# Attention with chunk selection and a mixture of experts: the first queries ahead of the last keys, the deviations a block ahead, the experts' second layer in fp32r

## The chip, the cores and the metric

The kernel runs on the 8 NeuronCores of one Trainium2 chip, two dies of four cores (0 to 3 and 4 to 7). Each core computes its own 256 of the 2048 rows of the output and projects the keys and values of all 2048 tokens itself; the cores exchange nothing. The metric is the device time of the slowest core in microseconds.

## The reference

```python
xn = layernorm(x)                                  # 2048 tokens, 512 wide
q, k, v = xn @ Wq.T, xn @ Wk.T, xn @ Wv.T          # 32 heads of 16
q, k = rope(q), rope(k)
kmean = k.reshape(32 chunks, 64).mean()            # gate = q . kmean, future masked, own chunk forced
sel = top4(gate)                                   # each query keeps 4 chunks of keys, and the causal part
p = softmax(where(allowed, q @ k.T / 4, -1e30))
o = rmsnorm(p @ v) * o_norm_weight * sigmoid(xn @ Wg1.T @ Wg2.T)
attn = o @ Wo.T
h = xn @ A[e].T ; y = h @ B[e].T / 64              # 8 experts of rank 64
ffn = y[argmax expert] * max(softmax(xn @ Wr.T + br))
return x + attn + ffn
```

## The kernel before

Each engine's program is written out by hand; the engines are held together by semaphores alone, so the order of every queue is the order of the source. There are two stages.

**Stage A** (to some 139 us) makes keys, values, queries and key means. The tokens come in four blocks of 512. Weights and tokens are split in a high and a low fp32r part and each product is three fp32r matmuls (`project_keys`, L724 in the rows is `v_tile`, L696 is `project_keys`). Ten "units" (`UNITS`, L107) go through one chain: TensorE projects the unit (128 x 512 for keys, 128 x 256 for queries; two halves), VectorE multiplies with cosine and sine (`rotate`, L1375 to L1378), GpSimd adds the products (`rotation_sums`, L1642 and L1643), and then the result is split in three bf16 parts: `high` on ScalarE (L1110), `residual` on GpSimd (L480), `middle` on ScalarE (L1115), `lowest` on GpSimd (L470, ends in `lo_done`). The parts go to DRAM (`store_parts`, L551) and come back replicated in the layout that the scores need (`load_queries` L584, `load_stack` L539). A unit is written (1, g, n) for the keys of heads 16g to 16g+15 and block n, and (0, g, 0) for the queries of those heads. Units 0 to 5 are the keys of blocks 0 to 2; the last four are, in this order, keys of half 0 and block 3 (unit 6), queries of half 0 (unit 7), keys of half 1 and block 3 (unit 8), queries of half 1 (unit 9).

The key sums of a half (`key_sums`, VectorE) are turned and ordered by small matmuls (`turn_means` L856, `order_means` L863), split in three parts (`split_means`), stored (`store_means` L567) and loaded back (`load_means` L575). `first_gates` (L748) multiplies queries and key means of the first eight heads; it waits for both loads. `spread` (L660) brings the inverse deviations of a block of tokens to a row that `fold` multiplies into the rotation table. `gate_factor` (L876) makes the output gate; it waits for `ld_gate` at 32, which counts two loads: wg2 (early) and wa, the experts' first weights, whose place in SBUF is that of Wq, so that wa can be loaded only when the last query projection is done (`proj_done` at NU).

All DMAs are issued by one queue, SyncE's. It takes its instructions in order, and a wait holds all that is behind it.

**The passage to stage B**: `expert` (L933) is the experts' first layer, 12 fp32r matmuls for each of two tiles of 128 queries; `turn_hidden` (L940) transposes; `expert_output` (L948) is the second layer, in plain fp32, two tiles by four steps, each step one matmul of 128 x 512 that the trace holds as two instructions. Between the steps stand the pieces of the score maxima of heads 0 and 1 (`piece`, L810 and L815 on TensorE, L1502 on VectorE), two PSUM banks in turn.

**Stage B** is a loop over 32 heads on TensorE, ScalarE and VectorE: `scores` (L833), exponentials, `values` (L848). It begins with the first `scores`, and nothing in it is altered.

## Time and profile before

| | us |
|---|---|
| runs shown, median of 2 (lowest, highest) | 321.27 (320.22, 322.32) |
| the profiled execution | 319.61 |
| its span on core 3, the slowest | 317.8 |
| spans of the 8 cores | 313.5 to 317.8 |
| TensorE busy on core 3 | 299.1 |
| GpSimd busy on core 3 | 105.3 |
| first gates begin, core 3 | 129.47 |
| experts' first layer begins, core 3 | 139.88 |
| stage B begins (first scores), core 3 | 159.34 |

The span runs from the first to the last instruction of a core; 319.61 us is the whole execution, 1.8 us more. Times below are on core 3, counted from the start of its span.

### The profile page before, as it was taken

To read this page: it belongs to the slowest core of one execution; us is meant where nothing else is said; L and a number is where in the kernel's file an instruction comes from. 1 tells how busy PE (TensorE), PEld (TensorE's weight loads), DVE (VectorE), ACT (ScalarE), POOL (GpSimd) and SP (SyncE) were. 2 spreads that over 40 slices of the span, in tenths; PEclk is the share of its full clock that TensorE was granted. 3 is DMA by queue.
4 is the path that set the end of the run, shared out by engine and by line. 5 is a ranking of instruction groups with operands and counts; after the bars stand their busy time and mean duration, and the time that the engine had idled before them with its cause. 6 is when DMAs were issued, how large, how long until landed. Compare 5 with 4: busy or idle time off the path is not lost.

```text
span 317.8 us, 9344 instructions; the slowest of 8 cores (313.5 to 317.8 us)
## 1 busy us (share of the span) xinstructions
PE 299.1 (94%) x3874; PEld 217.2 (68%) x3874; DVE 227.3 (72%) x600; ACT 181.3 (57%) x265; POOL 105.3 (33%) x86
## 2 busy tenths in 40 slices
PE   8599999999999969799989999999999999999975
PEld 7268788888867657575356677667766776677744
DVE  0778979867574352735488998989899898977443
ACT  1504372243213267314168878888888888888860
POOL 0005396790768983420020270304030040311120
PEclk9989989989999979799999999999999999999999
DMA  6998860896030967999913323423333343222001
GB/s 132 302 284 243 266 237 2 153 379 194 2 98 26 210 161 111 263 173 186 239 58 103 83 71 103 100 72 87 103 101 79 76 101 105 79 74 54 2 0 68
DMA packets 28777, 41.13 MB, mean 129 GB/s; under 512 B 7600, under 2 KB 18608, under 8 KB 28096
## 3 DMA queue, kind: packets, MB, share of 16 engines
q1 hardware_dynamic: 28736, 40.54, 50.1%
q8 instruction: 31, 0.51, 0.7%
q14 instruction: 10, 0.08, 0.1%
HBM read 32.83 MB, written 7.70 MB: 128 GB/s over the span
## 4 chain that ended last, share of the span: by engine, by line
PE 55%; POOL 6%; issue 4%; DMA 4%; SPq 2%; DVE 2%; ACT 1%; POOLq 0%; DVEq 0%
PE ps L833 13%; PE ps L848 13%; PE ps L810 13%; PE ps L724 3%; PE ps L948 3%; POOL arena L480 2%; DMA m_parts<-kmp 2%; DMA qstack<-q_parts 2%; PE ps L933 2%; PE ps L1013 2%; PE ps L793 2%; POOL arena L1643 1%; PE ps L784 1%; POOL arena L470 1%; SPq L575 1%
## 5 line engine op out<-in xcount | busy, mean ns | idle before, releaser
L1502 DVE TENSOR_REDUCE arena<-ps 128x1 f32<-128x512 f32 x160 | 104.8, 686 | 21.2 <-PE ps L815 17.4
L1222 ACT ACTIVATE arena<-ps 128x1024 f32<-128x1024 f32 (+1 forms) x96 | 88.0, 918 | 14.6 <-PE ps L833 10.7
L810 PE MATMUL ps<-kstack,qstack 127*32 127x512 bf16 x640 | 73.8, 385 | 0.7 <-DVE arena L1502 0.4
L848 PE MATMUL ps<-arena,vall 128*17 128x256 f32 (+3 forms) x1024 | 64.0, 306 | 0.1
L833 PE MATMUL ps<-qstack,kstack 128*32 128x256 bf16 (+4 forms) x896 | 52.5, 253 | 0.0
L833 PEld LDWEIGHTS ps<-qstack,kstack 128*32 128x32 bf16 (+1 forms) x896 | 38.2, 97 | 12.1 <-issue 6.3
L848 PEld LDWEIGHTS ps<-arena,vall 128*17 128x17 f32 x1024 | 36.2, 96 | 6.7 <-ACT arena L1222 0.8
L487 POOL TENSOR_SCALAR maskq<-arena 128x256 bf16<-128x256 f32 x7 | 7.5, 1069 | 97.0 <-DVE arena L1495 97.0
L810 PEld LDWEIGHTS ps<-kstack,qstack 127*32 127x32 bf16 x640 | 24.1, 94 | 21.4 <-DVE arena L1502 17.9
L1110 ACT CAST arena<-arena 128x1024 bf16<-128x1024 f32 (+1 forms) x10 | 9.6, 960 | 40.0 <-POOL arena L1643 40.0
L724 PE MATMUL ps<-wh,xh 128*128 128x512 f32 x64 | 28.0, 437 | 0.2 <-DVE arena L1317 0.2
L724 PE MATMUL ps<-wl,xh 128*128 128x512 f32 x64 | 26.7, 417 | 0.0
L724 PE MATMUL ps<-wh,xl 128*128 128x512 f32 x64 | 26.6, 416 | 0.0
L815 PE MATMUL ps<-tri_sb,idb 128*32 128x64 bf16 x256 | 25.4, 193 | 0.0
L696 PE MATMUL ps<-xh,wh 128*128 128x512 f32 x56 | 23.3, 416 | 0.3 <-DVE kstack L1378 0.3
L696 PE MATMUL ps<-xl,wh 128*128 128x512 f32 x56 | 22.6, 403 | 0.0
L696 PE MATMUL ps<-xh,wl 128*128 128x512 f32 x56 | 22.5, 402 | 0.0
L1197 ACT COPY qstack<-ps 32x512 bf16<-32x512 bf16 (+1 forms) x32 | 17.6, 551 | 7.0 <-PE ps L784 6.1
L1384 DVE TENSOR_REDUCE ksum<-arena 128x16 f32<-128x1024 f32 x8 | 9.8, 1220 | 15.5 <-POOL arena L1643 15.5
L470 POOL TENSOR_TENSOR arena<-arena 128x1024 bf16<-128x1024 f32 (+1 forms) x9 | 19.1, 2121 | 2.7 <-ACT arena L1115 2.3
L1102 ACT ACTIVATE vall<-ps,arena 128x512 f32<-128x512 f32 x16 | 11.3, 712 | 13.7 <-PE ps L724 11.7
L480 POOL TENSOR_TENSOR arena<-arena 128x1024 f32<-128x1024 f32 (+1 forms) x9 | 18.4, 2042 | 1.9 <-ACT arena L1110 1.4
(169 smaller groups left out, 517.6 us busy)
## 6 DMA issues: line engine op xcount, KB each, us to landing
k_parts<-arena SPq DMA_DIRECT2D x16, 384.0 KB, 6.4
kstack<-k_parts SPq DMA_DIRECT2D x32, 192.0 KB, 3.3
kstack<-k_parts SPq DMA_DIRECT2D x32, 128.0 KB, 3.1
qstack<-x SPq DMA_DIRECT2D x3, 1024.0 KB, 12.0
arena<-rope SPq DMA_DIRECT2D x4, 512.0 KB, 12.0
qstack<-xt SPq DMA_DIRECT2D x2, 1024.0 KB, 10.7
kstack<-k_parts SPq DMA_DIRECT2D x32, 64.0 KB, 3.0
qstack<-q_parts SPq DMA_DIRECT2D x12, 128.0 KB, 4.3
```

Source lines behind the costliest of these rows:

```text
L470: ops.tensor_tensor(parts[:, v % 4, :, 2, 0:wd], rot[:, v % 4, :, 0:wd], parts[:, v % 4, :, 1, 0:wd], ALU.subtract).then_inc(lo_done, 1)
L480: ops.tensor_tensor(rot[:, v % 4, :, 0:wd], rot[:, v % 4, :, 0:wd], parts[:, v % 4, :, 0, 0:wd], ALU.subtract).then_inc(res_done, 1)
L696: mm = pe.matmul(pbank(u, half), a[:, 0, k, m * P:(m + 1) * P], b[:, n % 2, k, :], start=(k == 0 and a is wh and b is xh), stop=(k == KT - ...
L724: mm = pe.matmul(ps[:, V_BANKS[t % len(V_BANKS)], :], a[:, n % 2, k, at:at + P], b[:, 1, k, :], start=(k == 0 and a is xh and b is wh), st ...
L810: mm = pe.matmul(o, qstack[0:P - 1, h, q0:q0 + 32], kstack[0:P - 1, h % RING, key:key + BW], start=True, stop=(r > 0), tile_position=(0, at))
L815: mm = pe.matmul(o[:, 0:CH], idb[:, at:at + 32], tri_sb[:], start=False, stop=True, tile_position=(0, at))
L833: mm = pe.matmul(dst[r:r + wide, at:at + q1 - q0], kstack[:, h % RING, j * P + r:j * P + r + wide], qstack[:, h, q0:q1], start=True, stop= ...
L848: mm = pe.matmul(PV[32 * r:32 * r + VW, q0:q1], v4[:, h, j, :], prob[:, i % PROBS, at:at + q1 - q0], start=(j in PV_FIRST), stop=(j in PV_ ...
L1102: nc.scalar.activation(v4[:, :, t, 0:HD], ps[:, V_BANKS[t % len(V_BANKS)], :].rearrange("p (h d) -> p h d", h=NH), ACT.Copy, scale=rstd[:, ...
L1197: nc.scalar.copy(qstack[KR:P, h:heads[-1] + 1:2, :], MISCB[KR:P, 0:NQ * len(heads)].rearrange("p (h c) -> p h c", c=NQ)).then_inc(misc_rea ...
L1222: nc.scalar.activation(prob[:, i % PROBS, 0:WIDTH[g]], s2_pair(i)[:, 0:WIDTH[g]], ACT.Exp, scale=float(HD) ** -0.5).then_inc(exp_done, 1)
L1502: nc.vector.tensor_reduce(mxp[:, h % 2, n:n + 1], S1[i % 2], AX.X, ALU.max).then_inc(s1_read, 1)
```

## The change

1. The order of the last four units becomes: queries of half 0 (unit 6), keys of half 0 and block 3 (unit 7), keys of half 1 and block 3 (unit 8), queries of half 1 (unit 9). Unit 6 is split by VectorE instead of GpSimd (`residual` and `lowest`), and the semaphores of the splitting are now one for each of four buffers, so that a unit may finish ahead of an earlier one.
2. On SyncE's queue the first queries are stored and loaded first, then come the keys of unit 7, the means of half 0, then wa, the first two stacks, and the means of half 1 behind the stacks.
3. On TensorE `gate_factor` moves ahead of `v_tile(11)`, `first_gates(0)` ahead of `v_tile(12)`, the turning of the means of half 1 behind `v_tile(13)` and their ordering behind `v_tile(15)`.
4. `spread(2)` and `spread(3)` come one block earlier, with other PSUM banks for the values.
5. The experts' second layer becomes three fp32r matmuls a step: ScalarE and GpSimd split wb, ScalarE and VectorE split the hidden values (`hidden`, `hidden_low`).

```diff
@@ units
-UNITS = [(1, g, n) for n in range(NB - 1) for g in range(2)] + [(1, 0, NB - 1), (0, 0, 0), (1, 1, NB - 1), (0, 1, 0)]
+UNITS = [(1, g, n) for n in range(NB - 1) for g in range(2)] + [(0, 0, 0), (1, 0, NB - 1), (1, 1, NB - 1), (0, 1, 0)]
-V_BANKS = (0, 1, 6)
+V_BANKS = (0, 1, 6, 0, 6, 0, 1, 6, 0, 1, 6, 0, 1, 6, 0, 1)
-FOLDS_BEFORE_V = (1, 2, 4, 4)
+FOLDS_BEFORE_V = (1, 3, 4, 4)
@@ sync
+            store_parts(6)
+
+            sp.wait_ge(ln_step, 3 * NB)
+            load_queries(0)
+            store_parts(7)
+            store_means(0)
+            load_means(0)
             sp.wait_ge(proj_done, NU)
             sp.dma_start(wa_sb, wa).then_inc(ld_gate, 16)
-            store_parts(6)
-            store_means(0)
-            store_parts(7)
-            load_means(0)
-
-            sp.wait_ge(ln_step, 3 * NB)
-            load_queries(0)
 
             sp.wait_ge(rot_done, NU)
-            sp.dma_start(kstack[KR:P, :, :], krows.unsqueeze(1).broadcast_to((NCH, RING, S))).then_inc(ld_rows, 16)
             for s, n in slot_uses(1, 0):
                 sp.wait_ge(st_part[s], 32 * n)
             load_stack(0)
+            load_stack(1)
+            store_parts(8)
+            store_parts(9)
+            sp.dma_start(kstack[KR:P, :, :], krows.unsqueeze(1).broadcast_to((NCH, RING, S))).then_inc(ld_rows, 16)
             sp.wait_ge(st_part[2], 64)
             sp.wait_ge(st_part[3], 64)
             sp.dma_start(wb_sb, wb).then_inc(ld_wb, 16)
-            load_stack(1)
-            store_means(1)
-            store_parts(8)
-            store_parts(9)
             load_stack(2)
             load_stack(3)
+            store_means(1)
             load_means(1)
@@ tensor
-            project_keys(6, 0)
-            project_keys(6, 1)
+            for half in range(2):
+                project_queries(6, half)
             low_rank()
-            project_queries(7)
-            project_keys(8, 0)
-            project_keys(8, 1)
+            for u in (7, 8):
+                project_keys(u, 0)
+                project_keys(u, 1)
+            project_queries(9, 0)
             turn_means(0)
-            project_queries(9)
+            project_queries(9, 1)
             order_means(0)
             v_tile(8)
             turn_logits()
             v_tile(9)
-            turn_means(1)
             v_tile(10)
-            order_means(1)
+            gate_factor()
             v_tile(11)
-            gate_factor()
-            v_tile(12)
             first_gates_ready()
             first_gates(0)
+            v_tile(12)
             v_tile(13)
+            turn_means(1)
             v_tile(14)
             first_gates(1)
             v_tile(15)
+            order_means(1)
@@ expert_output
-                    pe.wait_ge(hm_done, t + 1)
-                    pe.wait_ge(ld_wb, 16)
-                mm = pe.matmul(ps[:, 4 + t, :], hm[:, k, t * P:(t + 1) * P], wb_sb[:, k, :], start=(k == 0), stop=(k == KT - 1))
+                    pe.wait_ge(hm_split, t + 1)
+                    pe.wait_ge(wb_split, 2)
+                for a, b in ((hmh, wbh), (hml, wbh), (hmh, wbl)):
+                    mm = pe.matmul(ps[:, 4 + t, :], a[:, k, t * P:(t + 1) * P], b[:, k, :], start=(k == 0 and a is hmh and b is wbh),
+                                   stop=(k == KT - 1 and b is wbl))
@@ scalar, behind the last v_copy
+            act.wait_ge(ld_wb, 16)
+            for i in range(2):
+                nc.scalar.copy(wbh[:, 2 * i:2 * i + 2, :], wb_sb[:, 2 * i:2 * i + 2, :]).then_inc(wb_high, 1)
@@ vector
+            rotate(6)
+            key_sums(5)
+            residual(nc.vector, dve, 6)
+            lowest(nc.vector, dve, 6)
+            rotate(7)
+            key_sums(7)
+            def hidden_low(t):
+
+                dve.wait_ge(hm_high, t + 1)
+                nc.vector.tensor_tensor(hml[:, :, t * P:(t + 1) * P], ps[:, 4 + t, :].rearrange("p (k c) -> p k c", k=KT),
+                                        hmh[:, :, t * P:(t + 1) * P].bitcast(F32), ALU.subtract).then_inc(hm_split, 1)
             for n in range(NP_):
                 piece(0, n)
+                if n in (1, 2):
+                    hidden_low(n - 1)
@@ gpsimd
+            rotation_sums(6)
             lowest(nc.gpsimd, pool, 4)
-            rotation_sums(6)
             residual(nc.gpsimd, pool, 5)
             lowest(nc.gpsimd, pool, 5)
             rotation_sums(7)
-            residual(nc.gpsimd, pool, 6)
             residual(nc.gpsimd, pool, 7)
-            lowest(nc.gpsimd, pool, 6)
+            rotation_sums(8)
             lowest(nc.gpsimd, pool, 7)
-            rotation_sums(8)
+            residual(nc.gpsimd, pool, 8)
             rotation_sums(9)
-            residual(nc.gpsimd, pool, 8)
             lowest(nc.gpsimd, pool, 8)
+            for i in range(2):
+                pool.wait_ge(wb_high, i + 1)
+                nc.gpsimd.tensor_tensor(wbl[:, 2 * i:2 * i + 2, :], wb_sb[:, 2 * i:2 * i + 2, :], wbh[:, 2 * i:2 * i + 2, :].bitcast(F32),
+                                        ALU.subtract).then_inc(wb_split, 1)
```

What the edits do to three queues, from the point where unit 5 has been stored. In the rows `arena` is the work area in SBUF, and `lo_done_2` is the semaphore of the split buffer 2. First SyncE's queue before (k_parts is the store of unit 6, q_parts of unit 7):

```order
L588 DMA arena<-wa 128x2048 [waits proj_done]
L551 DMA k_parts<-arena 128x3x512 [waits lo_done]
L551 DMA k_parts<-arena 128x3x512
L567 DMA m_parts<-kmp 128x192 [waits km_step]
L551 DMA q_parts<-arena 128x3x256 [waits lo_done]
L551 DMA q_parts<-arena 128x3x256
L575 DMA mstack<-m_parts 16x16x32 [waits st_km0]
L575 DMA mstack<-m_parts 16x16x32 x5
L584 DMA qstack<-q_parts 16x16x256 [waits st_part3,ln_step]
L584 DMA qstack<-q_parts 16x16x256 x5
```

and the same queue now (q_parts is unit 6, k_parts unit 7):

```order
L558 DMA q_parts<-arena 128x3x256 [waits lo_done_2]
L558 DMA q_parts<-arena 128x3x256
L591 DMA qstack<-q_parts 16x16x256 [waits st_part2,ln_step]
L591 DMA qstack<-q_parts 16x16x256 x5
L558 DMA k_parts<-arena 128x3x512 [waits lo_done_3]
L558 DMA k_parts<-arena 128x3x512
L574 DMA m_parts<-kmp 128x192 [waits km_step]
L582 DMA mstack<-m_parts 16x16x32 [waits st_km0]
L582 DMA mstack<-m_parts 16x16x32 x5
L602 DMA arena<-wa 128x2048 [waits proj_done]
```

The load of wa has moved from the head of this stretch to its end, behind two round trips through DRAM. TensorE before, around `gate_factor` (L876, between the last matmuls of `v_tile(11)` and the first of `v_tile(12)`):

```order
L724 MATMUL ps<-wh,xh 128x512
L724 MATMUL ps<-wl,xh 128x512
L724 MATMUL ps<-wh,xl 128x512
L876 MATMUL ps<-lr,arena 128x256 [waits ld_gate,proj_read]
L876 MATMUL ps<-lr,arena 128x256 x3
L724 MATMUL ps<-wh,xh 128x512 [waits v_read]
```

and now (L884, between `v_tile(10)` and `v_tile(11)`):

```order
L732 MATMUL ps<-wh,xh 128x512
L732 MATMUL ps<-wl,xh 128x512
L732 MATMUL ps<-wh,xl 128x512
L884 MATMUL ps<-lr,arena 128x256 [waits ld_gate,proj_read]
L884 MATMUL ps<-lr,arena 128x256 x3
L732 MATMUL ps<-wh,xh 128x512 [waits v_read]
```

The rows read alike: the wait on `ld_gate` is unchanged, and stands one value tile earlier. GpSimd now, from the sums of unit 6 to the `lowest` of unit 7 (L1671 and L1672 are the sums, L487 `residual`, L478 `lowest`):

```order
L1671 TENSOR_TENSOR arena<-kstack 128x256 [waits lo_done_2,proj_read]
L1672 TENSOR_TENSOR arena<-kstack 128x256
L478 TENSOR_TENSOR arena<-arena 128x2x512 [waits mid_done_0]
L487 TENSOR_TENSOR arena<-arena 128x1024 [waits ks_done,hi_done_1]
L478 TENSOR_TENSOR arena<-arena 128x2x512 [waits mid_done_1]
L1671 TENSOR_TENSOR arena<-kstack 128x512 [waits lo_done_3,proj_read]
L1672 TENSOR_TENSOR arena<-kstack 128x512
L487 TENSOR_TENSOR arena<-arena 128x1024 [waits ks_done,hi_done_3]
L1671 TENSOR_TENSOR arena<-kstack 128x512 [waits lo_done_0,proj_read]
L1672 TENSOR_TENSOR arena<-kstack 128x512
L478 TENSOR_TENSOR arena<-arena 128x2x512 [waits mid_done_3]
```

The `residual` and `lowest` of unit 6 (buffer 2) are gone from this queue, and the sums of units 6 and 8 stand ahead of a `lowest`.

## Rows read from the trace of the kernel before

**Rows 1.** The page, busy time of core 3: busy us, share of the span, instructions.

```profile
PE 299.1 (94%) x3874; PEld 217.2 (68%) x3874; DVE 227.3 (72%) x600; ACT 181.3 (57%) x265; POOL 105.3 (33%) x86
```

**Rows 2.** Waits of TensorE, 90 to 135 us: total us, times, longest us.

```profile
PE ps L856 <- DVE arena L1326: 3.4, 1, 3.4
...
PE ps L748 <- DMA qstack<-q_parts: 2.4, 1, 2.4
```

**Rows 3.** Timeline of TensorE, 104 to 140 us: start us, us, instructions.

```profile
104.31 0.50 PE L724 MATMUL ps<-wh,xh 128*128 128x512 f32 x1
...
122.09 1.99 PE L876 MATMUL ps<-lr,arena 16*128 16x256 f32 x8
...
124.01 0.50 PE L724 MATMUL ps<-wh,xh 128*128 128x512 f32 x1
...
129.47 0.37 PE L748 MATMUL ps<-mstack,qstack 96*128 96x32 bf16 x8 [2.44 <-DMA qstack<-q_parts]
...
137.06 0.48 PE L724 MATMUL ps<-wh,xh 128*128 128x512 f32 x1
...
139.88 0.39 PE L933 MATMUL ps<-xh,wh 128*128 128x512 f32 x1
```

**Rows 4.** Windows: stretch, us, busy of each engine, granted TensorE clock, DMA, GB/s.

```profile
113.90:117.30 3.40, 3.35 (x9) 2.67 (x10) 2.75 (x7) 2.02 (x4) 2.24 (x2) 0.51 0.55 147
```

**Rows 5.** Timeline of SyncE's queue, 103 to 162 us: start us, us, DMA issues.

```profile
103.85 0.35 SPq L588 DMA_DIRECT2D arena<-wa  x1
...
108.71 0.89 SPq L551 DMA_DIRECT2D k_parts<-arena  x2
...
109.64 0.88 SPq L567 DMA_DIRECT2D m_parts<-kmp  x1
...
116.22 3.84 SPq L575 DMA_DIRECT2D mstack<-m_parts  x6
...
120.19 3.74 SPq L584 DMA_DIRECT2D qstack<-q_parts  x6
...
161.63 0.56 SPq L539 DMA_DIRECT2D kstack<-k_parts  x1
```

**Rows 6.** DMA issues of core 3: count, KB each, us from issue to landing.

```profile
arena<-wa SPq DMA_DIRECT2D x1, 1024.0 KB, 8.2
...
arena<-wb SPq DMA_DIRECT2D x1, 1024.0 KB, 9.7
...
q_parts<-arena SPq DMA_DIRECT2D x2, 192.0 KB, 5.1
...
m_parts<-kmp SPq DMA_DIRECT2D x1, 48.0 KB, 6.6
```

**Rows 7.** The same of core 7, 98 to 112 us.

```profile
arena<-wa SPq DMA_DIRECT2D x1, 1024.0 KB, 6.0
...
m_parts<-kmp SPq DMA_DIRECT2D x1, 48.0 KB, 3.3
```

**Rows 8.** Groups of GpSimd, 78 to 119 us: count, busy us, mean ns, idle before.

```profile
L480 POOL TENSOR_TENSOR arena<-arena 128x1024 f32<-128x1024 f32 x4 | 8.6, 2142 | 1.4 <-ACT arena L1110 1.4
...
L1642 POOL TENSOR_TENSOR arena<-kstack 128x512 f32<-128x512 f32 x4 | 5.2, 1288 | 11.4 <-DVE kstack L1378 11.4
...
L1642 POOL TENSOR_TENSOR arena<-kstack 128x256 f32<-128x256 f32 x2 | 1.5, 727 | 0.0
```

**Rows 9.** Timeline of TensorE, 148 to 160 us: second layer and first scores.

```profile
148.91 1.13 PE L948 MATMUL ps<-arena 128*128 128x512 f32 x2
...
150.30 1.13 PE L948 MATMUL ps<-arena 128*128 128x512 f32 x2
...
159.34 0.29 PE L833 MATMUL ps<-qstack,kstack 128*32 128x256 bf16 x4
```

**Rows 10.** Timeline of VectorE: the same four subtractions beside GpSimd, and alone.

```profile
47.76 6.39 DVE L1358 TENSOR_TENSOR xl<-qstack,xh 128x512 fp32r<-128x512 f32 x4
...
73.22 2.50 DVE L1358 TENSOR_TENSOR xl<-qstack,xh 128x512 fp32r<-128x512 f32 x4 [0.93 <-ACT xh L1081]
```

More of the change, by code:

```diff
@@ L92, with v_reads_before @@
 PV_LAST = {14, 15, 12, 11}
-V_BANKS = (0, 1, 6)
+V_BANKS = (0, 1, 6, 0, 6, 0, 1, 6, 0, 1, 6, 0, 1, 6, 0, 1)
+def v_reads_before(t):
+    return max((i + 1 for i in range(t) if V_BANKS[i] == V_BANKS[t]), default=0)
 W_MEAN = (6, 0)
@@ L173, in s1_at @@
     return S1_USES.index((h, n))
-MISC_USES = [("low rank", 0), ("km turned", 0), ("km ordered", 0), ("logits", 0), ("km turned", 1), ("km ordered", 1), ("gates", 0), ("gates", 1), ("masks", 0),
+MISC_USES = [("low rank", 0), ("km turned", 0), ("km ordered", 0), ("logits", 0), ("gates", 0), ("km turned", 1), ("gates", 1), ("km ordered", 1), ("masks", 0),
              ("max", 0)]
@@ L1186, in _ @@
                                      ACT.Sigmoid).then_inc(sig_done, 1)
-            for t in range(12, ST):
-                v_copy(t)
+            v_copy(12)
+            v_copy(13)
+            turned_means(1)
+            v_copy(14)
+            v_copy(15)
+            act.wait_ge(ld_wb, 16)
+            for i in range(2):
+                nc.scalar.copy(wbh[:, 2 * i:2 * i + 2, :], wb_sb[:, 2 * i:2 * i + 2, :]).then_inc(wb_high, 1)
             def first_mask_rows():
@@ L1414, in _ @@
             rotate(2)
+            fold(2)
             rotate(3)
@@ L1532, in _ @@
                     masked(nc.vector, dve, 0)
-            dve.wait_ge(lo_done, NU)
+                    route_weight()
+            split_means(1)
+            for s in range(4):
+                dve.wait_ge(lo_done[s], len(range(s, NU, 4)))
             dve.sem_inc(b_init, 1)
```

123 lines of the change are left out of this document (60 added, 63 removed).

## The prediction, made blind

> **What bounds the kernel now.** I read the page's busy times first: TensorE is busy for 299.1 of 317.8 us [rows 1], so time is lost only where TensorE waits or runs slowly. The waits of TensorE between 90 and 135 us show two that matter [rows 2]: 3.4 us at `turn_means(1)`, and 2.4 us at the first gates, which wait for the queries' load. The windows show a price behind the first: from 113.9 to 117.3 the granted clock was 0.51, the 1.2 GHz level, after TensorE had stood still for 3.4 us; 3.4 us at 0.51 cost 3.4 x 0.49 = 1.7 us [rows 4]. The second wait comes from a chain that SyncE's timeline shows [rows 5]: the keys of unit 6 are stored at 108.71 (when GpSimd has finished them), the means at 109.64, they have landed at 116.22, the means' loads are issued until 120.19, the queries' after them, and the gates begin at 129.47 [rows 3]. From the experts' first layer at 139.88 [rows 3], which I call X, TensorE has no wait on stage A: to the end of the span are 317.8 - 139.88 = 177.9 us, and whatever moves X moves the end.
>
> So two questions set the forecast: when does TensorE reach X now, and how long is it from X to the first scores at 159.34 [rows 9]?
>
> **The waits that go.** GpSimd loses the splitting of a query unit, `turn_means(1)` stands two tiles later, and the queries are loaded before anything else. Both waits of rows 2 lose their cause. TensorE's own work up to `v_tile(8)` is the same in another order (queries for keys; `spread` costs the same wherever it stands, and the tiles behind it find their banks read), so the tile begins at 104.31 [rows 3] less 0.4 for a small wait on ScalarE that goes: 103.9. Three value tiles of 2.8 to 2.9 (137.06 to 139.88 [rows 3]) and the turned logits, some 0.4, bring it to `gate_factor` at 113.0.
>
> **The wait that comes.** `gate_factor` still waits for wa. Before, wa was issued at 103.85 [rows 5] and took 8.2 us [rows 6], 10 us ahead of its use at 122.09 [rows 3]. Now it stands behind the first queries, unit 7 and the means, each with a round trip. I follow the queue.
> - *GpSimd until `lowest(7)`.* An operation on 128 x 1024 takes 2.1 us, a pair of sums 2.5, a pair for queries 1.4 [rows 8]. Before, it finished unit 6 at 108.7 [rows 5] after sums of three key units and one query unit, three and a half residuals (the half of the query unit counts 1.1) and three lowests. Now four key sums, one query sum, three of each: 2.5 - 1.1 = 1.4 us more. It begins some 1.4 us earlier, as the first rotation no longer stands behind a fold of 1.2, and my walk through its waits (for ScalarE's casts and the key sums) gives 4.7 us in place of 5.7. So `lowest(7)` ends at 108.7 + 1.4 - 1.4 - 1.0 = 107.7. I keep 106.5 to 109.2.
> - *The queries.* `lowest(5)` ends ahead of that by sums, residual, sums and lowest, 2.5 + 2.1 + 2.5 + 2.1, and 1.6 of waits: at 96.9. The store of unit 5 takes 0.9 to issue, the second half of the queries' goes out 1.1 later, it lands after 5.1 [rows 6], and six loads take 3.7 to issue [rows 5]: 96.9 + 0.9 + 1.1 + 5.1 + 3.7 = 107.7. The two conditions meet, and the queue is free for unit 7 at 107.7.
> - *Means, then wa.* Store of unit 7 0.9, means landed 6.6 later [rows 6], their six loads 3.95 (116.22 to 120.19 [rows 5]): wa is issued at 119.2 and lands at 127.4. TensorE has stood still since 113.0, for 14.4 us, and ScalarE stands at the same wait with the split of the normalised queries and `v_copy(11)` behind it. On TensorE two gates, five value tiles, `turn_means(1)` and the experts are behind it.
>
> How long wa takes with loads behind it is not certain: 8.2 us where nothing followed for 5 us, 9.7 for wb, as large, with a stack loaded behind it [rows 6]. The Trainium skill (DMA: Bandwidth & Descriptors, Queues, rings and completion order) says that descriptors of one ring are consumed in ring order, by which what is issued behind wa does not hold it: 8.2, landing at 127.4. By the row of wb it is 128.9. I take 8.2, and keep 6.0 [rows 7] and 9.7 as ends; for the means 3.3 [rows 7] below, and 6.6 above.
>
> **From there to X.** `gate_factor` takes 1.9 (122.09 to 124.01 [rows 3]), five value tiles 14.2, two gates, the turn and the ordering of the means 1.3 by their pitches: 17.4. For the restart I take the slow stretch of rows 4 again, 1.7. No pause of 14 us is in this stretch; 0 is the lower end, twice as much the upper. X = 127.4 + 17.4 + 1.7 = 146.5, against 139.88: **+6.6 us**. ScalarE's run behind the wait (two casts, two table loads, sigmoids, `v_copy(12)` and (13)) ends just under 1 us ahead of `first_gates(1)`; if it is later, X is later by as much.
>
> **VectorE beside GpSimd.** `residual(6)` and `lowest(6)` read two SBUF tensors while GpSimd works. Four such subtractions took 6.39 us beside GpSimd and 2.50 without [rows 10], so each costs up to 1 us more, and GpSimd loses some too. The Trainium skill (SBUF — State Buffer, Who interferes with whom) has such an operation and a reading GpSimd exclude each other for a whole instruction. By the row `lowest(7)` is 0 to 1 us later, by the page as much as 2.1 (one GpSimd operation). I leave it out of the sum, within the 109.2 above.
>
> **The second layer.** Two steps in fp32 are 1.39 apart (148.91, 150.30 [rows 9]) with a piece between; the step itself is 1.06 of it. Three fp32r matmuls at 2.82 / 12 = 0.235 are 0.70. Eight steps: 8 x 0.36 = 2.9 us at most. What is added lies elsewhere: the split of wb is two casts of 1.05 on ScalarE and two subtractions of 2.4 on GpSimd, ready at about X + 6.4, and used at X + 9.0 (148.91 - 139.88); if that cover of 2.6 us is gone, each us late is a us. VectorE's two `hidden_low` of 0.7 stand between pieces; the first step needs the first of them, ready at X + 9.0 as well. With VectorE filled, the second piece bank is read later, and `max_rows(0)` waits for the maxima. Walking through: eight steps 5.6, six pieces 2.6, `max_rows` 0.45, waits 0.2, so the first scores at X + 9.0 + 8.8 = X + 17.8, against X + 19.5. **-1.7 us**; the ends are 0 and -2.9.
>
> **The sum.** +6.6 - 1.7 = +4.9 us on the profiled execution of 319.6: 324.5. That execution lies 1.7 under the median of the runs shown, 321.3, so 326.2 beside it. About 2% (6.4 us) is what a measurement of this kernel can tell from no change; the forecast is slower, but within it.
>
> **The rivals.**
> - *Short round trips: not slower.* Core 7's means landed in 3.3 and its wa in 6.0 [rows 7], 5.5 us less together than core 3's 14.8. If all cores see such times, wa lands at 121.9, X is 141.0 and the time 326.2 - 5.5 = 320.7. It decides when wa lands by 122.5. For it: fewer stores are in flight behind the means now. Against: cores of one die load together, and the slowest of eight counts.
> - *wa does not bind, the means' load does.* The change would do just what its words say if wa landed before 117. Then the first gates wait for the means: loads issued until 119.2, landed 3.3 later (a small transfer [rows 7]), 122.5; from the gates to X 12.6 and 1.7 for the clock: 136.8, -3.1 - 1.7 = -4.8: 316.5. Against it stands the queue's order alone, where wa is the last.
> - *Stage B waits as well.* The means of half 1 are now ordered after `v_tile(15)`, so SyncE stands at them until X + 1.6; landing 6.6, six loads 4, six of queries 3.7, the four constants and wo 2.3: X + 18.2. The stack of head 4, issued before at 161.63 [rows 5], 2.3 us after the first scores, is free to go at X + 20, behind wo's 8 us transfer, and is wanted at about X + 26. It is just in time; if the means take 10 us as a landing among other traffic, TensorE waits 3 to 4 us: 330.
> - *Everything a little longer.* wa 9.7, `lowest(7)` at 109.2, twice the slow stretch: 1.5 + 1.5 + 1.7 more, 331.
>
> **How the numbers follow.** Forecast 0.60 (its own range 323 to 329), short round trips 0.15, wa does not bind 0.05, stage B too 0.12, everything longer 0.08. The range of 320 to 331.5 leaves out the second rival, part of the first and the far end. Slower by over 2%, over 327.7, takes the last two and 0.11 of the forecast: 0.31. Faster by over 2% would need less than 314.9, below the second rival's 316.5: 0.03. Within: 0.66.
>
> **What would show it.** The waits of TensorE should have one of 12 to 16 us at `gate_factor` (L884), none over 1 us at the first gates or the turned means; SyncE's timeline should issue wa near 119; the windows behind it should have 3 to 4 us at half the granted clock; X near 146.5, first scores 17.8 later, and from there the same 158.5 as now. If `gate_factor` does not wait, or wa is issued before 112, the forecast is wrong in its main term; if the first scores come 19 us behind X, the second layer's term is; if a wait on a stack stands in the first heads, the third rival holds.

## The result and the profile after

| | before | after |
|---|---|---|
| runs, median (lowest, highest), us | 321.67 (319.12, 323.38), 10 runs | 330.39 (328.30, 345.15), 11 runs |
| ratio, 95% interval | | 1.0274 [1.0213, 1.0335] |
| span of the slowest core, us | 317.8 | 327.7 |
| spans of the 8 cores | 313.5 to 317.8 | 321.5 to 327.7 |

The kernel became slower, by 8.7 us and by more than 2%. In some runs the cores of a die have a lower granted clock, as in the one of 345.15 us, and the ratios here and below leave out such runs, though the profiles of two experiments ("late loads behind stack 5" and "Wo by itself") come from slower ones. On the page of after, on core 1, TensorE has as much to do as in [rows 1] (299.2 us busy against 299.1), and the span is 9.9 us longer. The first of these rows is the page's busy time, then come the line of TensorE by slices and the one of its granted clock:

```profile
PE 299.2 (91%) x3882; PEld 220.1 (67%) x3882; DVE 233.4 (71%) x604; ACT 183.3 (56%) x267; POOL 106.7 (33%) x86
...
PE   8599999999998902999998999999999999999975
...
PEclk9989989989999975599999999999999999999999
```

Two slices of 8.2 us are almost empty (the 15th and 16th), and the clock is at half in the second of them and in the one behind it. The waits of TensorE between 20 and 170 us (us in total, times, longest) name the cause:

```profile
PE ps L884 <- DMA arena<-wa: 15.2, 1, 15.2
PE ps L864 <- DVE ksum L1401: 0.9, 1, 0.9
```

Both waits of [rows 2] are gone: the turning of half 1, which cost 3.4 us, does not wait, and neither do the first gates (L756). The 0.9 us at L864 are another wait, that of half 0 for its key sums, at 102.38 (2.0 us on core 4). In place of the two of [rows 2] stands one of 15.2 us (11.4 to 15.2 on the eight cores). TensorE's timeline, to be held against [rows 3, 9]:

```profile
129.10 3.75 PE L884 MATMUL ps<-lr,arena 16*128 16x256 f32 x8 [15.20 <-DMA arena<-wa]
132.78 0.79 PE L732 MATMUL ps<-wh,xh 128*128 128x512 f32 x1
...
138.07 0.44 PE L756 MATMUL ps<-mstack,qstack 96*128 96x32 bf16 x8
...
150.67 0.50 PE L943 MATMUL ps<-xh,wh 128*128 128x512 f32 x1
...
159.87 0.50 PE L959 MATMUL ps<-wh,xh 128*128 128x512 f32 x1
160.20 0.39 PE L959 MATMUL ps<-wh,xl 128*128 128x512 f32 x1
160.43 0.40 PE L959 MATMUL ps<-wl,xh 128*128 128x512 f32 x1
...
161.09 0.50 PE L959 MATMUL ps<-wh,xh 128*128 128x512 f32 x1
...
169.00 0.29 PE L841 MATMUL ps<-qstack,kstack 128*32 128x256 bf16 x4
```

`gate_factor` takes 3.75 us where it took 1.99. The windows behind the wait say why (the number ahead of the last two is the granted clock); against [rows 4] there are three stretches and not one:

```profile
129.00:133.00 4.00, 3.90 (x9) 2.69 (x10) 1.27 (x2) 1.03 (x1) 0.00 (x0) 0.50 1.13 188
133.00:137.00 4.00, 4.00 (x10) 3.13 (x11) 0.00 (x0) 0.00 (x0) 0.00 (x0) 0.50 1.03 153
137.00:141.00 4.00, 4.00 (x22) 2.96 (x22) 2.25 (x21) 2.68 (x3) 0.11 (x1) 0.80 1.13 241
```

SyncE's timeline, which answers to [rows 5], shows the queue in front of wa:

```profile
105.78 3.83 SPq L591 DMA_DIRECT2D qstack<-q_parts  x6
109.66 2.93 SPq L558 DMA_DIRECT2D k_parts<-arena  x2
112.64 0.53 SPq L574 DMA_DIRECT2D m_parts<-kmp  x1
116.82 3.75 SPq L582 DMA_DIRECT2D mstack<-m_parts  x6
120.61 0.44 SPq L602 DMA_DIRECT2D arena<-wa  x1
```

wa is issued at 120.61, where it was issued at 103.85, and lands after 8.4 us. The store of unit 7 begins when two things are done: `lowest(7)` on GpSimd, at 109.43 (107.29 and 2.14), and the issue of the queries' loads, at 109.61 (105.78 and 3.83). Both come 1.7 to 1.9 us later than the forecast 107.7, since both follow from `lowest(5)`. GpSimd's timeline, and VectorE's operations that stand beside it:

```profile
79.66 1.67 POOL L1671 TENSOR_TENSOR arena<-kstack 128x512 f32<-128x512 f32 x1 [6.10 <-DVE kstack L1395]
81.29 1.73 POOL L1672 TENSOR_TENSOR arena<-kstack 128x512 f32<-128x512 f32 x1
...
90.61 2.14 POOL L478 TENSOR_TENSOR arena<-arena 128x1024 bf16<-128x1024 f32 x1
92.71 2.59 POOL L487 TENSOR_TENSOR arena<-arena 128x1024 f32<-128x1024 f32 x1
96.45 2.16 POOL L478 TENSOR_TENSOR arena<-arena 128x1024 bf16<-128x1024 f32 x1 [1.16 <-ACT arena L1127]
...
107.29 2.14 POOL L478 TENSOR_TENSOR arena<-arena 128x1024 bf16<-128x1024 f32 x1
```

```profile
79.50 2.38 DVE L1375 TENSOR_TENSOR xl<-qstack,xh 128x512 fp32r<-128x512 f32 x2
...
91.33 1.97 DVE L487 TENSOR_TENSOR arena<-arena 128x512 f32<-128x512 f32 x1 [0.83 <-ACT arena L1122]
93.98 1.87 DVE L478 TENSOR_TENSOR arena<-arena 128x512 bf16<-128x512 f32 x1 [0.69 <-ACT arena L1127]
```

By these rows the time went as follows, on the slowest core of each profile.

| point | forecast | measured | new part |
|---|---|---|---|
| TensorE reaches `gate_factor` | 113.0 | 113.9 | |
| wa issued | 119.2 | 120.6 | |
| `gate_factor` starts | 127.4 | 129.1 | +1.7 |
| X, the experts' first layer | 146.5 | 150.7 | +2.5 |
| first scores | X + 17.8 | X + 18.3 | +0.5 |
| from there to the end | 158.5 | 158.7 | +0.2 |

The last column adds up to 4.9 us, which with the forecast 4.9 makes the 9.9 between the spans, but for rounding.

### The profile page after: what moved, and what is told of

It reads as the page before. It is cut to its first block, busy times and chain, and to the rows that moved or that the text cites. A ratio compares the mean times of both kernels' runs of the same rounds, so it can differ in the third digit from the quotient of the medians.

```text
span 327.7 us, 9359 instructions; the slowest of 8 cores (321.5 to 327.7 us)
## 1 busy us (share of the span) xinstructions
PE 299.2 (91%) x3882; PEld 220.1 (67%) x3882; DVE 233.4 (71%) x604; ACT 183.3 (56%) x267; POOL 106.7 (33%) x86
## 4 chain that ended last, share of the span: by engine, by line
PE 72%; DVE 8%; DMA 8%; POOL 5%; SPq 4%; issue 3%; ACT 1%; POOLq 0%; DVEq 0%
PE ps L841 13%; PE ps L856 13%; PE ps L818 12%; PE ps L732 11%; PE ps L703 5%; DMA arena<-wa 3%; PE ps L689 2%; PE ps L959 2%; DMA vall<-wqkv 2%; PE ps L655 2%; PE ps L943 2%; DMA q_parts<-arena 2%; PE ps L1025 2%; PE ps L801 2%; POOL arena L487 1%
## 5 line engine op out<-in xcount | busy, mean ns | idle before, releaser
L1520 DVE TENSOR_REDUCE arena<-ps 128x1 f32<-128x512 f32 x160 | 104.8, 686 | 19.3 <-PE ps L823 16.6
L818 PE MATMUL ps<-kstack,qstack 127*32 127x512 bf16 x640 | 73.8, 385 | 0.7 <-DVE arena L1520 0.4
L818 PEld LDWEIGHTS ps<-kstack,qstack 127*32 127x32 bf16 x640 | 24.2, 94 | 19.4 <-DVE arena L1520 15.9
L487 POOL TENSOR_TENSOR arena<-arena 128x1024 f32<-128x1024 f32 x8 | 17.5, 2197 | 2.8 <-DVE ksum L1401 2.8
L478 POOL TENSOR_TENSOR arena<-arena 128x1024 bf16<-128x1024 f32 x8 | 17.5, 2199 | 1.2 <-ACT arena L1127 1.2
L884 PE MATMUL ps<-lr,arena 16*128 16x256 f32 x8 | 3.7, 642 | 15.2 <-DMA arena<-wa 15.2
```

What stands on the lines that cost most here:

```text
L478: ops.tensor_tensor(parts[:, v % 4, :, 2, 0:wd], rot[:, v % 4, :, 0:wd], parts[:, v % 4, :, 1, 0:wd], ALU.subtract).then_inc(lo_done[v % 4 ...
L487: ops.tensor_tensor(rot[:, v % 4, :, 0:wd], rot[:, v % 4, :, 0:wd], parts[:, v % 4, :, 0, 0:wd], ALU.subtract).then_inc(res_done[v % 4], 1)
L818: mm = pe.matmul(o, qstack[0:P - 1, h, q0:q0 + 32], kstack[0:P - 1, h % RING, key:key + BW], start=True, stop=(r > 0), tile_position=(0, at))
L1520: nc.vector.tensor_reduce(mxp[:, h % 2, n:n + 1], S1[i % 2], AX.X, ALU.max).then_inc(s1_read, 1)
```

## The experiments

Theory: the place of wa in SyncE's queue makes the wait, the wait makes the slow stretch, and both together are the loss. Its rivals were that another load (the means', a stack's) would bind just as late, that the slow stretch belongs to the transfers and not to the pause, and that the second layer is part of the loss. Each kernel is compared with the kernel before on its own chip, since the time of that one lay between 318.1 and 322.5 us on the chips used. The summary first:

| experiment | ratio, 95% interval | wait at `gate_factor`, us |
|---|---|---|
| wa ahead of the first queries | 1.0057 [1.0008, 1.0107] | none |
| wa ahead of the means' loads | 1.0139 [1.0080, 1.0197] | 4.2 to 8.9 |
| before, wa late | 1.0472 [1.0417, 1.0528] | 5.4 to 12.2 |
| the wait filled | 1.0223 [1.0146, 1.0301] | filled |
| a tile restarts | 1.0237 [1.0118, 1.0355] | 10.9 to 14.3 |
| second layer alone | 0.9952 [0.9911, 0.9993] | none |
| wa first, gates later | 1.0111 [1.0068, 1.0155] | none |
| the same, wb earlier | 0.9998 [0.9954, 1.0042], again 0.9983 [0.9948, 1.0018] | none |
| late loads behind stack 5 | 0.9933 [0.9894, 0.9971] | none |
| second layer alone, late loads | 1.0128 [1.0079, 1.0178] | none |
| Wo by itself | 0.9840 [0.9789, 0.9890] | none |

### wa ahead of the first queries

```diff
             store_parts(6)
 
+            sp.wait_ge(proj_done, NU)
+            sp.dma_start(wa_sb, wa).then_inc(ld_gate, 16)
             sp.wait_ge(ln_step, 3 * NB)
             load_queries(0)
             store_parts(7)
             store_means(0)
             load_means(0)
-            sp.wait_ge(proj_done, NU)
-            sp.dma_start(wa_sb, wa).then_inc(ld_gate, 16)
```

> The changed kernel with one edit: SyncE waits for the last projection and issues wa ahead of load_queries(0). Theory 1 (the place of wa in the queue is the cause): wa is issued near 103.5, TensorE waits less than 1 us at gate_factor, and the wait that is left is one of 3 to 6 us at the first gates, for the loads of the means (issued until 120.6, landed 2.8 later, against TensorE's arrival near 118). The first layer of the experts begins at 137 to 140 instead of 150.7 on core 1, and the time falls by 10 to 13 us, to 317 to 320. Theory 2 (the new order of units and the splitting are what is slow, and any load would be waited for): a wait of 10 us or more comes back at the first gates or at another load, and the time stays above 326.

Most of the loss goes: 1.0274 becomes 1.0057, and the intervals are apart. That is 7 us and not the 10 to 13 expected. TensorE does not stand at `gate_factor`. But the change still gains nothing, as the next two loads of the same queue come due. The waits of TensorE on core 0, the slowest, 95 to 200 us:

```profile
PE ps L756 <- DMA mstack<-m_parts: 5.4, 1, 5.4
PE ps L818 <- issue: 2.9, 1, 2.9
```

The first gates wait for the means, and after them the clock is at 0.50 for some 4 us. The second wait stands ahead of the first piece (L818), which needs the mask rows that ScalarE copies (L1209, from 145.75 to 146.75). ScalarE does that copy behind its casts of wb, and its timeline shows it standing for wb, which was issued at 129.04 and took 14.7 us. Before the change nothing but the second layer itself waited for wb; part 5, which splits it on ScalarE ahead of the mask rows, gives that load an earlier reader.

```profile
143.74 1.99 ACT L1205 CAST wh<-arena 128x1024 fp32r<-128x1024 f32 x2 [5.99 <-DMA arena<-wb]
```

### wa ahead of the means' loads

```diff
             store_means(0)
+            sp.wait_ge(proj_done, NU)
+            sp.dma_start(wa_sb, wa).then_inc(ld_gate, 16)
             load_means(0)
-            sp.wait_ge(proj_done, NU)
-            sp.dma_start(wa_sb, wa).then_inc(ld_gate, 16)
```

> The changed kernel with wa issued between store_means(0) and load_means(0), a place in the middle: near 113 instead of 120.6. Theory 1 (each us that wa is issued later is a us of TensorE's wait): wa lands near 121.5, the wait at gate_factor is 7 to 9 us, and the means' loads land behind it, ahead of the first gates, so there is no second wait. The time lies 5 to 7 us under the changed kernel's, a ratio to before near 1.005. Theory 2 (the wait is not wa's alone): the wait at gate_factor stays above 12 us or a second one above 3 us follows.

The place in between gives a time in between, though 1.0139 and the expected 1.005 are apart, and its interval overlaps that of the kernel with wa first. On core 7, the slowest, wa is issued at 111.59, 9.0 us earlier than in after, but it takes 12.1 us to land, with the stores of unit 7 and of the means issued just ahead of it, so the wait shrinks only to 8.6:

```profile
123.87 3.74 PE L884 MATMUL ps<-lr,arena 16*128 16x256 f32 x8 [8.59 <-DMA arena<-wa]
```

The slow stretch stays as long as behind 15 us: `gate_factor` again takes 3.7 us, on every core, also on core 2, where the pause is only 4.2 us.

### The kernel before, with wa late

```diff
             load_queries(0)
+            sp.wait_ge(proj_done, NU)
+            sp.dma_start(wa_sb, wa).then_inc(ld_gate, 16)
```

(with the same two lines taken away at the head of this stretch of the queue)

> The kernel before with one edit: wa is issued behind load_queries(0) instead of ahead of the store of unit 6. Nothing else of the change is in it. Theory 1 (the place of wa is enough to lose the time): wa is issued near 124 and lands near 132, TensorE waits some 9 to 10 us at gate_factor, which stands at 122.1, the first gates wait for nothing then, a slow stretch of 8 us follows, and the time rises by 8 to 11 us, a ratio of 1.025 to 1.035. Theory 2 (the order of units, splitting and gates is the cause, and wa only shows it): the time rises by less than 4 us.

The one DMA, moved alone, makes the kernel before 4.7% slower, more than expected and more than the whole change. Core 2, the slowest:

```profile
115.01 0.38 PE L856 MATMUL ps<-idf,ksum 128*32 128x128 f32 x2 [3.43 <-DVE arena L1326]
...
135.47 3.75 PE L876 MATMUL ps<-lr,arena 16*128 16x256 f32 x8 [12.21 <-DMA arena<-wa]
```

Here the old wait of 3.4 us at the turned means stays and the new one is added, so the slow clock is paid twice. The change as a whole is thus the sum of a large loss and of gains that it does make.

### The wait filled with matmuls

```diff
                 pe.wait_ge(proj_read, NU)
+                for _ in range(60):
+                    pe.matmul(ps[:, 5, 0:P], mean_sb, mean_sb, start=True, stop=True)
                 pe.wait_ge(ld_gate, 32)
```

> The changed kernel with 60 matmuls of 128 x 128 added on a free PSUM bank ahead of gate_factor's wait for wa, so that TensorE works while it waits; they compute nothing that is used. Theory 1 (the slow stretch of 8 to 9 us behind the wait, at half the granted clock, comes from standing still, and costs some 4 us): the granted clock stays near 1.0 behind gate_factor, from there to the first gates TensorE takes 4.8 us instead of 9.0, and the time falls by 3.5 to 4.5 us if the matmuls end before wa lands. Theory 2 (gate_factor's matmuls or the DMA traffic slow TensorE there, whatever came before): the stretch stays near 9 us and the time does not fall.

TensorE's timeline on core 3, then the windows there:

```profile
115.24 13.56 PE L883 MATMUL ps<-maskq 128*128 128x128 f32 x120
128.73 1.99 PE L886 MATMUL ps<-lr,arena 16*128 16x256 f32 x8
133.51 0.37 PE L756 MATMUL ps<-mstack,qstack 96*128 96x32 bf16 x8
```

```profile
128.70:133.00 4.30, 4.30 (x19) 3.38 (x19) 0.00 (x0) 0.00 (x0) 0.00 (x0) 1.00 1.11 217
```

The transfers go on as before (share 1.11 and 217 GB/s, where after had 1.03 to 1.13), and the clock is at 1.00: the slow stretch belongs to the pause and not to the traffic. From `gate_factor` to the first gates it takes 4.8 us in place of 9.0, so that the restart costs 4.2 us on the slowest core, and 3.2 to 4.2 on the eight. The ratios of the two kernels (1.0223 and 1.0274) have intervals that overlap, and the time fell by 1.6 us by the ratios and not by the 3.5 to 4.5 expected: on core 3 the 60 matmuls still run when wa lands, at 125.1 (issued at 118.61, 6.5 us), and hold `gate_factor` until 128.73. It is the profile that shows the cost of the restart; the times do not.

### A value tile restarts TensorE

```diff
             v_tile(10)
-            gate_factor()
+            pe.wait_ge(ld_gate, 32)
             v_tile(11)
+            gate_factor()
```

> The changed kernel with the wait for wa ahead of v_tile(11) and gate_factor behind that tile: the same pause, but a value tile (128 rows by 128 columns of weights, fp32r) restarts TensorE instead of the output gate's fp32 matmuls of 16 rows. Theory 1 (the gate's matmuls keep the granted clock low for longer): the slow stretch is 3 to 4 us instead of 8 to 9, and the time falls by 2 to 2.5 us. Theory 2 (the length of the pause sets the length of the slow stretch, 14 us against 3.4): the slow stretch stays at 8 us or more, and the time is that of the changed kernel.

The work between the pause and the first gates is the same, in another order. Core 0:

```profile
122.72 0.79 PE L732 MATMUL ps<-wh,xh 128*128 128x512 f32 x1 [12.06 <-DMA arena<-wa]
127.98 1.99 PE L884 MATMUL ps<-lr,arena 16*128 16x256 f32 x8
129.91 0.37 PE L756 MATMUL ps<-mstack,qstack 96*128 96x32 bf16 x8
```

It takes 7.2 us here, 6.2 to 7.5 on the eight cores, against 8.0 to 9.0 in after and 4.8 without a pause. So 1.5 to 1.8 us of the 2.5 between the forecast 1.7 and the measured 4.2 hang on what TensorE restarts with. It is what `gate_factor` itself loses at half the clock (3.75 us for 1.99). The tiles stay slow about as long in both: 5.4 us on core 3 here, and in after from the first tile at 132.78 until past 138. So neither theory holds as it stands: the slow stretch is shorter than in after, but longer than the 3 to 4 us expected, and the times (two runs) do not tell the two kernels apart. The matmuls of `gate_factor` differ from those of a tile in two things, 16 rows of weights for 128 and plain fp32 for fp32r; which of the two matters was not tested.

### The second layer alone

The kernel before with part 5 of the change only (the splits of wb and of the hidden values, three fp32r matmuls a step).

> The kernel before with part 5 alone: the experts' second layer in three fp32r matmuls a step, with its splits. Theory 1 (the part gains what the changed kernel's trace shows between the start of the first layer and the first scores, 18.3 instead of 19.5 us): the time falls by 1.0 to 1.7 us, and TensorE does not wait for wb's split. Theory 2 (the added splits on ScalarE, GpSimd and VectorE cost what TensorE gains): the time stays within 0.5 us.

It gains 1.5 us by the ratio, with an interval that reaches from 0.2 to 2.8. From the experts' first layer to the first scores it takes 18.2 us (137.61 to 155.81 on core 2), where [rows 3, 9] give 19.5. The second layer is a gain, and by the profile, 1.3 us, it is smaller than 1.7.

### wa first, the first gates later

```diff
             v_tile(11)
-            first_gates_ready()
-            first_gates(0)
             v_tile(12)
             v_tile(13)
-            turn_means(1)
+            first_gates_ready()
+            first_gates(0)
             v_tile(14)
-            first_gates(1)
+            turn_means(1)
             v_tile(15)
+            first_gates(1)
             order_means(1)
```

> The kernel of the first experiment (wa ahead of the queries' loads) with the first gates moved behind v_tile(13) and the second behind v_tile(15). Theory 1 (the wait of 5 to 6 us at the first gates and the slow stretch behind it are all that kept that kernel from gaining): TensorE waits less than 1 us at the first gates, and the experts' first layer begins near 130 to 132. What is late next is wb: issued near 129, landed 10 to 15 us later, against a need of its split at 139, so TensorE waits some 5 to 9 us behind the first layer, and the time is 313 to 318. Theory 2 (something else keeps the passage back): the first layer still begins after 135.

The wait for the means falls to 1.0 us at most, and X comes 8 to 13 us earlier than the 139.88 of [rows 3], at 126.5 to 132.2. None of it arrives at the end: the time is 1.1% above that of before, where 313 to 318 us were expected. The gain is waited away at the piece behind ScalarE's split of wb, and a slow stretch follows (clock 0.50 from 146.9 to 150 on core 7), so that from X to the first scores it takes 28.1 us on core 7 in place of 18.3:

```profile
146.89 0.62 PE L818 MATMUL ps<-kstack,qstack 127*32 127x512 bf16 x4 [8.19 <-ACT qstack L1209]
```

### The same, with wb ahead of the stacks

```diff
+            sp.wait_ge(st_part[2], 64)
+            sp.wait_ge(st_part[3], 64)
+            sp.dma_start(wb_sb, wb).then_inc(ld_wb, 16)
             load_stack(0)
```

(wb goes from behind the stores of units 8 and 9 to here, the rows of chunk numbers from there to between the first two stacks, and GpSimd splits wb ahead of `masked(1)`)

> The same with wb issued ahead of the first stacks, right behind the loads of the means, and its split on GpSimd ahead of the masks of heads 4 to 7. Theory 1 (wb was the next late load): wb lands near 130 to 132, TensorE has no wait over 1.5 us between the first value tile of block 2 and the first scores, the first scores come near 148 to 150, and the time is 308 to 311, 2.5 to 3.5% under the kernel before. Theory 2 (the loads as a whole are the bound, some 3.4 MB between 120 and 137 us): a stack or the rows of chunk numbers are late instead, and the time stays at 313 or more.

The first scores now stand at 146.0 to 151.2, 8 us and more ahead of [rows 9], and still the time is that of before, 318.2 us, where 308 to 311 were expected. From the first scores to the end it takes 160.1 to 165.9 us where it took 158.5. The third rival of the prediction has come true, in a kernel where the passage is fast enough for it. Core 0:

```profile
165.21 0.62 PE L818 MATMUL ps<-kstack,qstack 127*32 127x512 bf16 x4 [5.12 <-DMA kstack<-k_parts]
```

SyncE's timeline there: the first part of head 4's stack is issued at 153.86, behind five loads that nothing needs so soon, one of them of 1 MB.

```profile
151.48 0.40 SPq L626 DMA_DIRECT2D arena<-xq  x1
...
153.38 0.43 SPq L628 DMA_DIRECT2D arena<-wo  x1
153.86 36.38 SPq L546 DMA_DIRECT2D kstack<-k_parts  x21
```

### The late loads behind head 5's stack

```diff
-            sp.dma_start(xres, xqr).then_inc(ld_res, 16)
-            for dst, src in ((sel_sb, sel), (means_sb, means), (onorm_sb, onorm), (wo_sb, wo)):
-                sp.dma_start(dst, src).then_inc(ld_b, 16)
...
                 load_stack(h + RING)
+                if h == 1:
+                    sp.dma_start(xres, xqr).then_inc(ld_res, 16)
+                    for dst, src in ((sel_sb, sel), (means_sb, means), (onorm_sb, onorm), (wo_sb, wo)):
+                        sp.dma_start(dst, src).then_inc(ld_b, 16)
```

> Kernel e7 with the five loads that no engine needs before the third batch of masks (queries' rows for the residual 512 KB, three small constants, Wo 1 MB) issued behind head 5's stack instead of ahead of head 4's. In e7 TensorE waits 1.4 to 6.9 us (5.1 on the slowest core) at a piece of head 4 for its stack, whose issue begins at 153.86 when head 0's scores are done, right behind those loads; its six first transfers take up to 8.9 us to land, against a median of 3.1 to 3.3 for the later ones. Theory 1 (the stack is late because its bytes stand behind 1.5 MB of loads on the same queues): the wait falls to under 1.5 us on every core, from the first scores to the end it takes about 159 us instead of 164, and the time is 313 to 315.5 us, 0.985 to 0.992 of the kernel before. Rival (the stack is late because it waits for its buffer, which head 0 gives back only when its scores are done, and issue of nine transfers takes 5.4 us): the wait stays at 3 to 5 us and the time at 317 to 318.5. Second rival: GpSimd, which waits for the residual's rows ahead of its next masks, gets late and gives the gain back at head 8: time 316 to 318, with a wait of TensorE for the masks in the profile.

The wait for the stack falls to 0.2 to 2.5 us (in the kernel before this one it was 1.4 to 6.9), not under 1.5 on every core as expected. The ratio is 0.9933, just above the 0.992 expected; its interval overlaps that of the kernel before this one. What is missing is a new wait that no theory had: TensorE waits at head 4 for `ld_b`, which counts Wo together with the small constants that TensorE does need. On core 7 it costs the wait and then a slow stretch, first the timeline, then the windows:

```profile
176.73 0.38 PE L841 MATMUL ps<-qstack,kstack 128*32 128x256 bf16 x4 [4.48 <-DMA arena<-wo]
```

```profile
175.00:180.00 5.00, 3.03 (x49) 1.99 (x53) 0.77 (x2) 1.02 (x1) 0.00 (x0) 0.68 0.30 84
```

### The second layer alone, with the same late loads

The edit of the last experiment on the kernel with part 5 alone.

> The kernel before with part 5 only (as e3) and, as in e8, the five late loads behind head 5's stack. Before shows no wait for a stack at head 4. If such a load costs only where a wait ends on it, the time is that of e3: 316.5 to 317.5, ratio 0.993 to 0.997. If the 1.5 MB slow the stage's other work by themselves (ring, SBUF ports), it falls another us or more, below 0.992.

Both expectations missed: 1.0128 against 0.9952 for part 5 alone. The same shared semaphore now makes a wait here, without a late stack that pays for it. Waits of TensorE on core 0, the slowest:

```profile
PE ps L860 <- DVE arena L1336: 3.4, 1, 3.4
PE ps L837 <- DMA arena<-wo: 2.8, 1, 2.8
```

The wait ends at 180.76, and the window from 182 to 184 us is at a clock of 0.50. These two account for some 4.5 of the 5.6 us between the ratios. On this core another 1.1 us are lost ahead of stage B, where it takes 19.3 us from X to the first scores in place of 18.2, at a clock of 0.81 to 0.83 from 139.8 to 150 though TensorE is busy throughout; cores 4 to 7 do not show it. Cores 3 and 7, which do not wait for Wo, take 160.3 and 160.1 us from the first scores to the end, the others 162.3 to 166.0. So Wo's wait goes with the loss, but it is not all of it: core 4, the longest, waits 2.1 us for Wo, and 1.3 for a stack and 3.0 for VectorE behind it. No run took Wo's wait alone out of this kernel.

### Wo by itself

```diff
                 load_stack(h + RING)
                 if h == 1:
-                    sp.dma_start(xres, xqr).then_inc(ld_res, 16)
-                    for dst, src in ((sel_sb, sel), (means_sb, means), (onorm_sb, onorm), (wo_sb, wo)):
+                    for dst, src in ((sel_sb, sel), (means_sb, means), (onorm_sb, onorm)):
                         sp.dma_start(dst, src).then_inc(ld_b, 16)
+                    sp.dma_start(xres, xqr).then_inc(ld_res, 16)
+                if h == 2:
+                    sp.dma_start(wo_sb, wo).then_inc(ld_wo, 16)
```

(the readers of the constants now wait for `ld_b` at three loads, and only the split of Wo for `ld_wo`)

> Kernel e8 with Wo on a semaphore of its own, issued behind head 6's stack, and the three constants ahead of the residual's rows. In e8 the stack came within 2.5 us, but TensorE then stood 0.7 to 4.5 us at the head of head 4's scores (L841) for Wo, whose semaphore it shares with the small constants that it does need there. Theory 1 (only that shared semaphore made the new wait): no wait for a load over 1.5 us in stage B except the stack's, and 0.5 to 1 per cent below e8's ratio of 0.993: 0.980 to 0.990 of the kernel before. Rival (GpSimd's split of Wo or the masks behind it get late, as Wo lands 5 us later): a wait of TensorE for the masks (L792) appears at head 8 and the ratio stays at 0.990 to 0.997.

> Kernel e7 once more, beside e12 and on the same chip, as chips differ by over one per cent in the time of the kernel before (318.1 and 322.5 us in two sessions). If the ratio is what carries over, it is 0.9954 to 1.0042 again, and e12 is below it by 1 to 2 per cent (the wait of 1.4 to 6.9 us for head 4's stack is gone).

0.984 [0.979, 0.989] beside 0.9983 [0.9948, 1.0018] on the same chip: this version is faster than before, by 1.6% with 1.1 to 2.1 as the interval (medians of 313.8 and 318.5 us), and by the two ratios some 4% faster than after, which ran on another chip. The waits of TensorE on core 1 between 95 and 200 us hold what is left of loads, and none for Wo:

```profile
PE ps L821 <- DMA kstack<-k_parts: 2.1, 1, 2.1
PE ps L867 <- DVE ksum L1404: 2.0, 1, 2.0
PE ps L759 <- DMA mstack<-m_parts: 1.2, 1, 1.2
```

So the change with these moves pays, but only when four loads (wa, wb, the stack of head 4, Wo) stand in the queue, and in the semaphores, where their readers need them. Of its parts only part 5 was measured by itself; which of the others pay is not shown, and this version also has its gates in another place.

## Why the prediction was right or wrong

- *The main term was right in mechanism.* A single new wait at `gate_factor` was forecast, with 14.4 us for 15.2, and its cause, wa behind two round trips on SyncE's queue. The three kernels that move wa alone show it.
- *"So `lowest(7)` ends at 107.7" missed by 1.7.* It ended at 109.43 (107.29 and 2.14). All of the 1.7 stands ahead of `lowest(5)`, which ended at 98.61 and not at 96.9; from there to `lowest(7)` it took the forecast 10.8. By the rows above it comes from four things, to within 0.2 us: GpSimd began at 79.66 and not at 78.7 (+0.9); its first two sums took 3.4 us for 2.5, beside VectorE's subtractions for the token split (L1375), which stood elsewhere before (+0.9); `residual(5)` took 2.59 for 2.14, beside VectorE's `residual(6)` (+0.45); and the waits were some 0.4 shorter. So work beside VectorE cost GpSimd 1.3 us, of which the prediction had named only the smaller place. `residual(6)` on VectorE begins at 91.33, while GpSimd works from 90.61 to 92.75, and ends at 93.30, some 0.6 us behind that end: the time that such an operation takes alone ([rows 10], 2.50 / 4). `lowest(6)` begins at 93.98, and ends at 95.85, 0.55 behind GpSimd's 95.30. Each waits for the other's whole instruction. With that rule of the Trainium skill (SBUF — State Buffer, Who interferes with whom) the trace agrees; but what `residual(6)` and `lowest(6)` cost `lowest(7)` was 0.45 us, within the 0 to 1 taken from the row and not the 2.1 given beside it, as GpSimd stood waiting for ScalarE anyway from 95.30 to 96.45.
- *The walk of the queue behind it came out by two errors of opposite sign.* The store of unit 7 began 2.0 us late and took 2.93 us to issue and not 0.9, and the means landed after 4.2 and not 6.6; wa was issued 1.4 us late. That it was so little is luck. Its landing was 8.4, and 8.2 had been taken.
- *"For the restart I take the slow stretch of rows 4 again, 1.7" is the step that failed most.* It cost 4.2 us on the slowest core. The prediction said that no pause of such a length was in the stretch, and gave 3.4 as the far end; even that was short. It also expected 3 to 4 us at half the clock, and there were some 9. The filled wait shows that the pause is the cause. The tile that restarts shows that 1.5 to 1.8 us of the cost are the matmuls of `gate_factor`, run at half the clock first. What sets the rest stays open: over the cores of after and of the two other kernels that wait at `gate_factor` for wa, pauses from 4.2 to 15.2 us were followed by slow stretches of 6.5 to 9.7 us, in no order of the pause.
- *The second layer: -1.7 became -1.1.* Its sign and the way were right. A step with a piece behind it takes 1.22 (159.87 to 161.09) where it took 1.39, so 0.17 and not 0.36 is gained in such a step: the first of the three matmuls is 0.33 ahead of the second, and not 0.235, where a piece in bf16 stands ahead of it (that the piece is the cause was not tested).
- *The rivals.* Short round trips did not happen: the means were quick, wa was not. "Everything a little longer", with 331 us and a chance of 0.08, is nearest to the 330.4: of its three prices two came true (GpSimd, the slow stretch), and the landing of wa did not. That its sum fits is partly luck: the restart cost 0.8 us more than its price, and the second layer gained 0.5 less. The first scores to the end took 158.7 us, so stage B did not wait; that rival is true only once the passage before it is faster.
- *The balance.* The forecast of no measurable change, 0.66, was wrong, as 8.7 us are above the 6.4 that the prediction named; slower had 0.31. The 330.4 lies within 320 to 331.5, near its end, and outside the 323 to 329 given for the likeliest case. The restart had been put in at 1.7 and the work beside GpSimd at nothing, and both cost more.

## What to carry to other kernels

On a queue that takes its DMAs in order, list the reader of each load with the time at which it is wanted, and sort by that; a load whose place in memory is free early and whose reader is early must not stand behind a store-and-reload of something else. When a passage is made faster, the next load of the same queue becomes the bound: here the means, wb, a stack and Wo came one after the other, and only the kernel with all of them moved gained more than 1%. Give a large load its own semaphore when small ones share its wait, and count for a pause of TensorE not its length alone but the slow clock behind it.

## What was not expected of the hardware

- Behind the pause of 15.2 us the granted clock stood at 0.50, the 1.2 GHz level, for the 8 us from 129 to 137, and at 0.80 in the next four. In the kernel in which a value tile restarts, on core 3 behind a pause of 11.3 us, it was at 0.50 from 126.96 to 132.40, 5.4 us. After the pause of 3.4 us in [rows 4] it was 3.4 us. What TensorE does first has a share in the price of a pause; the tiles were slow for some 3 to 6 us in both kernels.
- wb, 1024 KB, took 18.6 us to land in after and 14.7 with wa first, against 9.7 in [rows 6], with two stacks, the stores of two units and 512 KB of constant rows issued just ahead of it. wa, with the stacks issued behind it, took 8.4, and 6.8 with the queries' loads behind it (core 0 of the kernel with wa first). Both fit what the Trainium skill says (DMA: Bandwidth & Descriptors, Queues, rings and completion order), that descriptors are consumed in ring order. No run changed only what stands ahead of wb, so how much of its time the other cores' traffic makes is not shown.
- A DMA issue on SyncE usually takes 0.45 us; the two stores of unit 7 took 2.93 together, where the two of [rows 5] had taken 0.89. It is not this store alone: in before the two stores issued as the fourth and fifth of such a row of DMAs, at 110.57, took 2.17, and on five cores of after the store of the means took 1.7 to 2.0. Nothing in the profile says why.
